# Strips in pairs, and six of a batch's sixteen column loads turned by VectorE in 32x32 blocks

## What was changed

Two neighbouring strips (256 rows) are now taken together. Row 2p goes to the first strip and row 2p+1 to the second, on partition p; the nodes of a batch are numbered that way in `x`, `out`, `uT` and in the second operand of every adjacency product, which is read with a step of two elements where it was read in runs of 128. One column load (`col`, now counted by `r`, 16 of 1 MB for a batch) serves two units, with contiguous runs of 1024 bytes where they were 512. For the runs 4, 6, 8, 10, 12 and 14 of batches 1 to 7 the column load is four DMAs with runs of 256 bytes, which put each 32x32 block on the partitions of its place, and VectorE turns the blocks into `wt`; TensorE's eight transposes and ScalarE's copy are left out for those 12 of a batch's 32 units. The other units are turned as before, their `col` operand read with a step of two. `nat` has eight slots in place of six (`yT` and `tmp` are gone, `hT` serves in their place, with more waits). The degree steps on GpSimd work on two strips at once, and `kprod` follows in pairs. The places of some steps in the schedule are moved.

```diff
-NAT, COL, TURNED = 6, 4, 2
+UNITS, STRIPS, RUNS = 32, 16, 16
+NAT, COL, TURNED = 8, 4, 2
-TILES_AHEAD = NAT // 2
-HEAD_LAG = 4
+TILES_AHEAD = 5
+IN_TILES = STRIPS - TILES_AHEAD
+KPROD_LAG = (7, 8)
+VECTOR_RUNS = (4, 6, 8, 10, 12, 14)
...
-SECOND_STRIP_AT = [-1, 5] + STRIP_AT[2:]
-XNORM_AT = (1, 28)
-LAST_KPROD_AT = 67
+SECOND_STRIP_AT = [-1, 8] + STRIP_AT[2:]
+KPROD_AFTER = 6
+XNORM_AT = (1, 4)
...
-                if i and i - 1 not in (follows - 2, follows - 1):
-                    behind[first + at + 3].append(("kprod", k, i - 1))
-            behind[first + LAST_KPROD_AT].append(("kprod", k, STRIPS - 1))
+                if i % 2 and i > 1:
+                    behind[first + at + KPROD_AFTER] += [("kprod", k, i - 1), ("kprod", k, i)]
...
+    def on_vector(k, u):
+        return k > 0 and u // 2 in VECTOR_RUNS
...
         def tiles_of(rows, e):
-            return rows.rearrange("p (k e n) -> p e k n", e=2, n=P)[:, e, :, :]
+            return rows.rearrange("p (n e) -> p e n", e=2)[:, e, :]
...
+                    if on_vector(k, 2 * r):
+                        for a in range(4):
+                            o = 2 * j * P + a * 64
+                            sp.dma_start(col[a * 32:(a + 1) * 32, s:s + 2, :].rearrange("r s (g m) -> r (s g) m", m=64),
+                                         adj[k, h * PAIR:(h + 1) * PAIR, o:o + 64]
+                                         .rearrange("(g r) m -> r g m", r=32)).then_inc(col_loaded[s], 16)
+                    else:
+                        for q in range(2):
+                            o = h * PAIR + q * CHUNK
+                            sp.dma_start(col[:, s + q, :].rearrange("p (t m) -> p t m", m=2 * P),
+                                         adj[k, o:o + CHUNK, 2 * j * P:2 * (j + 1) * P]
+                                         .rearrange("(t p) m -> p t m", p=P)).then_inc(col_loaded[s], 16)
...
-                    sp.dma_start(rows_of(k, u), adj[k, i * P:(i + 1) * P, h * PAIR:(h + 1) * PAIR])\
+                    rows = adj[k, 2 * j * P:2 * (j + 1) * P, h * PAIR:(h + 1) * PAIR]
+                    sp.dma_start(rows_of(k, u), rows.rearrange("(p e) n -> p e n", e=2)[:, e, :])\
...
+                elif name == "turned":
+                    _, k, u = step
+                    if not on_vector(k, u):
+                        continue
+                    s = col_slot(k, u // 2)
+                    dve.wait_ge(col_loaded[s], 16 * col_count(k, u // 2))
+                    turned_slot_free(dve, k, u)
+                    blocks = col[:, s:s + 2, :].rearrange("p s (g q e) -> p e (s g) q", e=2, q=32)
+                    nc.vector.transpose(turned_to(k, u).rearrange("p (g r) -> p g r", r=32), blocks[:, u % 2, :, :])\
+                        .then_inc(flipped, 1)
...
                 elif name == "turned":
                     _, k, u = step
+                    if on_vector(k, u):
+                        continue
                     unit_pair_free(in_pair[step])
...
+                    blocks = col[:, s:s + 2, :].rearrange("p s (t m e) -> p e (s t) m", e=2, m=P)
+                    for t in range(H):
+                        mm = nc.tensor.transpose(unit_pair(k, u)[:, t * P:(t + 1) * P], blocks[:, u % 2, t, :],
+                                                 ident[:, :])
```

More of the change, by code:

```diff
@@ L40 @@
 FOLLOW = {
-    MEAN: [("fold", 0, 11), ("rows", 0, 12), ("norm", 0, 12), ("fold", 1, 15), ("product", 2, 15), ("rows", 1, 15),
+    MEAN: [("fold", 0, 11), ("rows", 0, 12), ("norm", 0, 12), ("fold", 1, 15), ("product", 0, 15), ("rows", 1, 15),
            ("strip", 0, 15), ("turn", 0, 15), ("stores", 0, 15), ("product", 1, 15), ("adds", 0, 15), ("msg", 0, 15),
@@ L75, in schedule @@
             head.append(("xscale", 0, 1))
-        done = u - 1 - HEAD_LAG
-        if done >= 0 and done % 2 == 0:
-            head.append(("kprod", 0, done // 2))
+        head += [("kprod", 0, i) for i in range(STRIPS) if i // 2 * 4 + KPROD_LAG[i % 2] == u]
     head += [("add", 0, UNITS - 1), ("sim", 0, UNITS - 1), ("mult", 0, UNITS - 1), ("coef", 0)]
-    head += [("kprod", 0, i) for i in range(STRIPS) if 2 * i + 1 + HEAD_LAG > UNITS - 1]
+    head += [("kprod", 0, i) for i in range(STRIPS) if i // 2 * 4 + KPROD_LAG[i % 2] > UNITS - 1]
     head += [("fold", 0, K_PRODUCT, g) for g in range(2)]
@@ L129, in transfers @@
     order = []
-    for u in range(UNITS):
-        order += [("col", 0, u), ("nat", 0, u)]
-        if u == 0:
+    for r in range(RUNS):
+        order += [("col", 0, r), ("nat", 0, 2 * r), ("nat", 0, 2 * r + 1)]
+        if r == 0:
             order.append(("x", 0))
-        if 4 <= u < 10:
-            order.append(("weight", 0, u - 4))
+        if 2 <= r < 5:
+            order += [("weight", 0, 2 * r - 4), ("weight", 0, 2 * r - 3)]
     for k in range(1, batches + 1):
@@ L141, in transfers @@
             break
[L142 to L145, removed]
+        order.append(("x", k))
+        for r in range(2):
+            order += [("col", k, r), ("nat", k, 2 * r), ("nat", k, 2 * r + 1)]
+        order += fills + outs[:1] + [("nat", k, 4), ("nat", k, 5), ("col", k, 2)] + outs[1:]
+        for r in range(3, RUNS):
+            order += [("col", k, r), ("nat", k, 2 * r), ("nat", k, 2 * r + 1)]
     return order + [("out", batches - 1, g) for g in range(2)]
@@ L170, in graph_stack, with strip_of, half_of @@
                                              if s[0] == "group" and s[2:4] == (MESSAGES, 1) and s[4] < 7)}
+    def strip_of(u):
+        return u // 4 * 2 + u % 2
+    def half_of(u):
+        return u // 2 % 2
+    def on_vector(k, u):
+        return k > 0 and u // 2 in VECTOR_RUNS
+    turned_n = {s[1:]: n + 1 for n, s in enumerate(s for s in steps if s[0] == "turned" and not on_vector(*s[1:]))}
+    flipped_n = {s[1:]: n + 1 for n, s in enumerate(s for s in steps if s[0] == "turned" and on_vector(*s[1:]))}
     def pair_of(k, u):
@@ L178, in graph_stack @@
     for s in steps:
-        if s[0] in ("turned", "sim"):
+        if s[0] == "sim" or s[0] == "turned" and not on_vector(*s[1:]):
             in_pair[s], held[pair_of(*s[1:])] = held[pair_of(*s[1:])], s
@@ L182, in graph_stack, with in_ring @@
             in_pair[s], held[WEIGHTS_PAIR] = held[WEIGHTS_PAIR], s
-    IN_TILES = UNITS - NAT
-    def in_tile(k, u):
-        return k == 0 and u < IN_TILES
+    def in_ring(k, u):
+        return k > 0 or u // 2 > IN_TILES
     def nat_slot(k, u):
@@ L193, in nat_count, with col_slot, col_moves, col_count @@
     def nat_count(k, u):
[L194 to L203, removed]
+        return sum(in_ring(n // UNITS, n % UNITS) for n in range(nat_slot(k, u), k * UNITS + u + 1, NAT))
+    def col_slot(k, r):
+        return 2 * r % (COL if k else HEAD_COL)
+    def col_moves(k, r):
+        return 4 if on_vector(k, 2 * r) else 2
+    def col_count(k, r):
+        return sum(col_moves(b, n) for b in range(k + 1) for n in range(RUNS)
+                   if col_slot(b, n) == col_slot(k, r) and (b, n) <= (k, r))
     def store_count(k, u):
@@ L268, in graph_stack @@
         x_loaded = sem("x_loaded")
-        tile_loaded = [sem(f"rows_in_tile_loaded{u}") for u in range(IN_TILES)]
+        head_loaded = {u: sem(f"head_rows_loaded{u}") for u in range(UNITS) if not in_ring(0, u)}
         nat_loaded = [sem(f"rows_loaded{i}") for i in range(NAT)]
-        col_loaded = [sem(f"columns_loaded{i}") for i in range(HEAD_COL)]
+        col_loaded = {i: sem(f"columns_loaded{i}") for i in range(0, HEAD_COL, 2)}
         wt_stored = [sem(f"turned_stored{i}") for i in range(TURNED)]
@@ L314, in u_from, with chunks_from, chunks_to, left_u @@
         def u_from(j):
-            return u_bank(j)
+            return u_bank(j).rearrange("c t p -> c p t")
         def u_to(j):
-            return uT[:, j // 2, :].rearrange("c (p t) -> c t p", t=T)[:, (j % 2) * H:(j % 2 + 1) * H, :]
-        def rows_of(k, u):
-            if in_tile(k, u):
-                return aT[:, u // 2 + TILES_AHEAD, u % 2 * PAIR:(u % 2 + 1) * PAIR]
-            return nat[:, nat_slot(k, u), :]
+            return uT[:, :].rearrange("c (p t) -> c p t", t=T)[:, :, j * H:(j + 1) * H]
+        def chunks_from(j, e):
+            return u_from(j)[e * C:(e + 1) * C].rearrange("c (h x p) t -> c x h p t", h=2, x=2)[:, e]
+        def chunks_to(j, e):
+            return uT_chunks[e * C:(e + 1) * C].rearrange("c h (p t) -> c h p t", t=T)[:, :, :, (j - 2) * H:(j - 1) * H]
+        def left_u(u, e):
+            nodes = uT[e * C:(e + 1) * C, u // 4 * 2 * P:(u // 4 + 1) * 2 * P]
+            return nodes.rearrange("c (n e) -> c e n", e=2)[:, u % 2, :]
+        def scratch(g):
+            return hT[:, g, :].rearrange("p (t c) -> p t c", c=C)
+        def rows_of(k, u):
+            r, e = u // 2, u % 2
+            if in_ring(k, u):
+                return nat[:, nat_slot(k, u), :]
+            if r < IN_TILES:
+                return aT[:, r + TILES_AHEAD, e * PAIR:(e + 1) * PAIR]
```

(113 more changed lines are left out.)

119 lines of the change are left out of this document (55 added, 64 removed).

## What the kernel has to compute

```python
# x: (8, 2048, 64), adj: (8, 2048, 2048), U: (2048, 16)
h = relu(layernorm(x))
Ws = 0.5 * (adj + swapaxes(adj, -1, -2))          # needs adj and its transpose
K  = Ws * sigmoid(U @ U.T)
d  = rsqrt(max(K.sum(-1), 1e-12))
x  = x + w_scale * einsum('bnm,bmc->bnc', K * d[:, :, None] * d[:, None, :], h)
h = relu(layernorm(x))
A = adj + eye;  x = x + (A @ h) / A.sum(-1)        # MEAN
h = relu(layernorm(x))
# three graph convolutions: H = [relu](adj @ (H Wm) + H Ws + b)   CONV0, CONV1, CONV2
x = x + H
h = relu(layernorm(x))
x = x + (adj / clip(adj.sum(-1), 1)) @ h           # MESSAGES
```

## Where the time went without the edit

| what | before |
|---|---|
| time, median of 3 runs | 1907.49 us (1905.83 to 1908.33) |
| the profiled execution: its time, its span | 1906.57 us, 1904.8 us |
| TensorE (PE) busy in the span | 1826.8 us, 96% |
| VectorE (DVE) busy | 1082.1 us, 57% |
| ScalarE (ACT) busy | 837.3 us, 44% |
| GpSimd (POOL) busy | 475.5 us, 25% |
| mean granted TensorE clock, share of full | 0.989 |
| DMA packets, bytes, mean rate | 385460, 513.81 MB, 270 GB/s |
| last chain of waits: PE, DVE | 86%, 7% |

### One profiled run, no edit

One profiled execution on the slowest core, in us unless ns is written; L12 is line 12 of the kernel. 1 busy time (PEld: TensorE's weight loads), 2 busy tenths in 40 slices (PEclk: granted clock), 3 DMA queues, 4 the chain that ended last, 5 costly groups with the idle time before them and its releaser, 6 DMA issues.

```text
span 1904.8 us, 26992 instructions
## 1 busy us (share of the span) xinstructions
PE 1826.8 (96%) x10056; PEld 754.4 (40%) x10056; DVE 1082.1 (57%) x1979; ACT 837.3 (44%) x1142; POOL 475.5 (25%) x1416
## 2 busy tenths in 40 slices
PE   5768999999999999999999999999999999999898
PEld 3333444334443444434443334433444334433332
DVE  7777455765466554665547654477546765463303
ACT  8863465225642355524554245532555235540000
POOL 3651233112330133311332124310243113330000
PEclk8999999999999999999999999999999999999999
DMA  9973698978989699996899978998798978968000
GB/s 309 340 241 119 214 304 270 402 260 259 314 280 416 214 288 296 305 397 216 283 291 340 349 237 285 298 364 312 234 294 277 409 236 278 296 209 339 1 1 11
DMA packets 385460, 513.81 MB, mean 270 GB/s; under 512 B 47282, under 2 KB 309554, under 8 KB 370994
## 3 DMA queue, kind: packets, MB, share of 16 engines
q1 hardware_dynamic: 352930, 394.50, 64.1%
q10 hardware_dynamic: 32400, 117.59, 15.3%
HBM read 390.40 MB, written 121.63 MB: 269 GB/s over the span
## 4 chain that ended last, share of the span: by engine, by line
PE 86%; DVE 7%; issue 2%; ACT 2%; POOL 2%; DMA 0%; DVEq 0%; POOLq 0%
PE pacc L784 57%; PE unit L702 11%; PE kacc L728 10%; PE unit L715 3%; PE pacc L761 2%; PE pacc L754 2%; PE pacc L737 1%; DVE stat L646 1%; DVE xb L628 1%; DVE tmp L627 1%; DVE xb L629 1%; DVE tmp L625 1%; DVE nat L601 0%; ACT uT L444 0%; DVE tmp L544 0%
## 5 line engine op out<-in xcount | busy, mean ns | idle before, releaser
L784 PE MATMUL pacc<-aT,stat 128*64 128x512 f32 x5120 | 1167.0, 598 | 6.3 <-issue 5.0
L784 PEld LDWEIGHTS pacc<-aT,stat 128*64 128x64 f32 x5120 | 345.5, 137 | 664.2 <-issue 660.2
L601 DVE TENSOR_TENSOR nat<-nat,col 128x1024 f32<-128x1024 f32 x224 | 264.6, 1221 | 209.6 <-ACT col L476 208.6
L608 DVE SCALAR_TENSOR_TENSOR nat<-nat,unit 128x1024 f32<-128x1024 f32 x228 | 269.3, 1218 | 174.9 <-ACT unit L486 174.7
L486 ACT ACTIVATE unit<-unit 128x1024 f32<-128x1024 f32 x246 | 238.2, 1008 | 292.3 <-PE unit L715 292.3
L476 ACT ACTIVATE col<-unit 128x1024 f32<-128x1024 f32 x224 | 217.4, 1021 | 268.7 <-PE unit L702 268.2
L411 POOL TENSOR_TENSOR tiny<-kdeg 128x1 f32<-128x1 f32 x128 | 36.5, 285 | 1009.9 <-DVE nat L608 973.7
L702 PE MATMUL unit<-ident,col 128*128 128x128 f32 x1968 | 248.2, 279 | 16.1 <-DVE aT L608 6.8
L702 PEld LDWEIGHTS unit<-ident,col 128*128 128x128 f32 x1968 | 217.1, 142 | 102.9 <-DVE nat L608 50.2
L461 ACT ACTIVATE nat<-nat 128x1024 f32<-128x1024 f32 x230 | 240.8, 1055 | 0.2 <-DMA nat<-in_adj 0.2
L728 PE MATMUL kacc<-nat,xs 128*64 128x512 f32 x920 | 219.2, 597 | 5.2 <-POOL xs L427 5.2
(11 more groups left out here) (99 smaller groups left out, 1150.4 us busy)
## 6 DMA issues: line engine op xcount, KB each, us to landing
col<-in_adj SPq DMA_DIRECT2D x256, 512.0 KB, 8.7
nat<-in_adj SPq DMA_DIRECT2D x230, 512.0 KB, 5.6
turned_adj<-col ACTq DMA_DIRECT2D x224, 512.0 KB, 7.8
aT<-turned_adj SPq DMA_DIRECT2D x56, 2048.0 KB, 15.2
aT<-in_adj SPq DMA_DIRECT2D x26, 512.0 KB, 8.5
xb<-in_x SPq DMA_DIRECT2D x8, 512.0 KB, 10.1
out<-xb SPq DMA_DIRECT2D x16, 256.0 KB, 10.3
aT<-in_L_gnn_U ACTq DMA_DIRECT2D x1, 128.0 KB, 3.1
```

The source lines that it names most:

```text
L601: nc.vector.tensor_tensor(rows, rows, turned_rows, ALU.add).then_inc(sum_ready, 1)
L608: nc.vector.scalar_tensor_tensor(rows, rows, 1.0, unit_pair(k, u)[:, :], ALU.mult, ALU.mult, accum_out=kdeg[:, u // 2, u % 2:u % 2 + 1]).t ...
L784: mm = nc.tensor.matmul(pacc[g][e * C:(e + 1) * C, :], rows[:, t, :], tiles_of(aT[:, t, g * PAIR:(g + 1) * PAIR], e), start=(first and t = ...
```

## Measured

Change in run time: +3.5%.

The changed kernel takes 1975.07 us (median of 4 runs, 1970.23 to 1976.63) against 1907.91 us before: ratio 1.0349, 95% interval 1.0329 to 1.037. It is slower by 67 us, where 1842 us was forecast.

A forecast was written before the change was run, and what follows sets the result against it. TensorE was taken to bound the kernel where batches overlap (227.76 of 230 us); 1907 - 82 (transposes) + 20 (column waits) - 3 (head) gave 1842 us, 8 times in 10 between 1815 and 1890.

The forecast's parts named there:

- 82 us off TensorE: Seven overlapped batches: twelve of 32 units' transposes leave TensorE, 11.8 us a batch, 7 x 11.8 = 82 us.
- 20 us back for column loads: Overlapped batches: DMA work of 204 to 219 us nearly ties TensorE's 218; column waits cost 2 to 4 us a batch.
- a small gain in the head: DMA-heavy head: wider packets free up to 12 us, paired products and longer lag return most; 3 us of gain.
- The turn on VectorE: In a batch, VectorE gains twelve turns of 1.22 us, 14.7 us, to about 148 of 218 us, staying off the path.
- the strongest way to slower: Products' operand in steps of two streams slower: TensorE's other 196 us a batch grow a tenth, 20 us lost; about 1980.
- slower by any cause: Whole kernel: the chance that the changed kernel is slower than before, put at 0.13.
- The narrow packets: Load queue, column packets: 25 to 35 ns for 256 bytes, six narrow runs of 4096 packets taking 614 to 860 engine-us.

## Looking back

### Why the prediction was wrong

The prediction took 82 us off TensorE for the transposes that VectorE takes over, gave 20 us back for column loads and reckoned with a small gain in the head: 1842 us. Measured was 1975 us, 67 us slower than before.

**The main cause is two costs that came along with the transposes' removal, together larger than it.** One is the new numbering of the nodes: every adjacency product reads its 512-column operand in steps of two elements, and so does `kprod`, the product with the scaled rows. With that one line put into the kernel before, nothing else changed, it took 1968.6 us in place of 1912.1, 56 us more; the matmul's median length went from 592 to 612 ns. Taken out of the changed kernel alone it gave back 38 us (1936.7), since the waits and the time at half clock grew. The other is the wait for the degree of a pair of strips: TensorE's waits for GpSimd's scaled rows went from 18.4 to 62.1 us. In the seven overlapped batches they went from none to 49.9 us, with a fall to half clock once in each batch behind one of them. With nine of GpSimd's thirteen dependent degree steps left out the changed kernel took 1888.1 us in place of 1975.1, 87 us less; with `kprod` just one group of products later and nothing left out it took 1921.5, 54 us less. With the operand in runs of 128 and the nine steps left out, which is no complete computation, it took 1833.6 us, 78 us under the kernel before.

**What the removed transposes are worth: right.** 672 transposes at a mean of 117.8 ns are 79 us, against 82 forecast, and 64 us of it show as less transposing in the seven batches, since the transposes that stay became slower. That the 1833.6 us without the two costs is near the 1842 of the sum is in part luck: the 20 us for loads did not come, the slower transposes (16 us) had no term, and the short degree steps shorten the head as well. The turn on VectorE takes 1236 ns, against 1.22 us assumed, and VectorE does not set the pace: it is busy for 143.8 of 230 us.

**The step that failed first: no term in the sum for the operand's step of two.** It was named only as the strongest way to slower, with a tenth on TensorE's other work, 20 us a batch, and the sum went on as if it were free. The size was overrated: the mean distance between adjacency products rose by 10.4 ns, 4.7%. Over 6144 products of 512 columns that is about 64 us by estimate, and the line alone measured 56, two thirds of the 82 us counted as gain. The chance was underrated, with 0.13 for slower by any cause. No row of the kernel before showed such a read by a product, so its price was unknown, not zero. The Trainium skill, SBUF — State Buffer (section on the DMA port swizzle, its note on cachelines), says that SBUF has 16-byte lines and needs at least two hits in each for full bandwidth, which by that rule leaves a step of 8 bytes free. These runs disagree: 592 to 612 ns for the moving operand. The measurement decides.

**The second step that failed: the time taken off TensorE was counted as gained in full, and pairs of strips were weighed for the head alone.** The prediction said that products in pairs and a longer lag give most of the head's gain back, and counted 3 us of gain. In truth the head lost 10.7 us (137.4 to 148.1), and with short degree steps it took 130.9. Its waits for scaled rows were not longer than before (12.2 us, 18.4 before); the time at half clock was (41.0 us, 24.2 before). With the short steps that is 21.2 us, so the pair's chain has a part in it; why the clock falls more often there stays open. In the seven batches, where no term was set for it, idle time rose by 42 us.

A pair's chain starts only when all four of its units are multiplied; it holds thirteen dependent steps, of which some stretch from 0.20 to 1.16 us while VectorE adds two SBUF operands, and takes 5.9 us (median). The schedule puts four groups of products (32 matmuls, 7.4 us) between the pair's last similarity matmuls and its `kprod`. But 3.5 us of these are over when the chain starts, behind ScalarE's sigmoid and VectorE's product, and at the wait that ends at 737.9 us 4.0 us were left. Before, a strip's product stood one strip later, with the next strip's sixteen transposes among the work between. Each of the runs 4, 6, 8, 10, 12 and 14 that VectorE turns comes right behind a pair, so its sixteen transposes, 2.1 us, were taken out of the cover; TensorE's pause there lasts 2.07 us. This ties the waits to what was removed: with TensorE turning all columns again the waits in the seven batches fell from 49.9 to 5.0 us, with the pairs and the thirteen steps in place, and of 91 us of transposes only 40 showed in the time. TensorE was busy for 227.76 of 230 us in a stretch of the kernel before, and its work was also the cover for a chain on another engine. The GPSIMD Engine Reference of the Trainium skill (Specifications) states that GpSimd shares its SBUF interfaces with VectorE and contends with VectorE instructions that have two SBUF inputs. The trace agrees: before the wait that ends at 737.9 us a step of 1.16 us runs under such an add, while the steps under VectorE's block transpose just before it stay at 0.19 to 0.23 us.

**A smaller one that was missed: the transposes that stay.** Their weights, too, are read in steps of two; the weight load's median went from 140 to 209 ns and a transpose's mean distance from 117.8 to 132.6 ns. For 1104 transposes in the seven batches that is 16 us. No run changed this read alone, so that the step is the cause is argued from the match, not shown.

**The term for the loads was wrong.** 20 us of waits for columns were put in because DMA work (204 to 219 us a batch; its own terms add up to 205 to 220) and TensorE work (218 us) would nearly tie. No such waits came: the DMA share in the stretch is 0.87 where it was 0.89, and with TensorE at 227.24 of 230 us in the kernel without the two costs it could stand at 0.93. The narrow packets were also cheaper than assumed. Durations of the load queue's packets in the two traces:

```
packet       before: count, median, mean ns     after: count, median, mean ns
256 B         33536   18   18.7                  172800   18   22.3
512 B        262144   27   29.2                   16384   27   27.8
1024 B            -                               88064   46   50.6
```

Estimated were 25 to 35 ns for 256 bytes and 56 for 1024; the error began with 35 ns for 512 bytes, where the trace has a mean of 29.2: the rest of that queue's bytes were priced at the store queue's rate, 164 ns for 4096 bytes, and its 4096-byte packets took a mean of 203 ns.

### What to carry to other kernels

When a change takes work off the busiest engine, look for the waits that this work covered: list each product that waits for a chain on another engine, and compare the chain's length with what is left between. A change of layout that serves one operation alters the read of every other one; an access step that no row of the profile shows has an unknown price, and putting that one line into the old kernel measures it alone. Waits of TensorE cost more than their length when the clock falls behind them, and one place in the order (here 54 us for one group) can decide whether they occur.

### What the runs showed of the hardware that was not expected

A float32 matmul with 512 columns takes a median of 612 ns with its moving operand in steps of two elements (8 bytes), against 592 ns in runs of 128; the weight load of a 128x128 float32 operand, also in steps of two, takes a median of 209 ns against 140. The products' weights kept their layout, and their load stayed at 134 to 137 ns.

A GpSimd operation on 128x2 elements took 0.20 us alone and up to 1.2 us under VectorE's adds of two SBUF operands. Of 62 degree steps that met such an add alone, 61 took over 0.4 us, and each held step ended within 0.1 us behind the add's end. None of the 331 that met the block transpose alone, and none of the 63 that met a VectorE product with one operand in PSUM, took over 0.24 us.

A pause of TensorE of 2.07 us in an otherwise full stretch was followed, 1.1 us after work went on, by 3.4 us at half of the granted clock, in which pairs of matmuls started 0.85 us apart in place of 0.45. The runs don't show why other waits of a like length in the same batch were not followed by one.
